# A cross-interaction recommender tower on eight cores: rectified steps summed by GpSimd, a far product moved, and a second set of warming matmuls

## The diff under test

Each step's y1 is rectified by ScalarE into `y1_plus` (into `acc1` for step 0), and GpSimd adds it to `acc1`. In the last step the three reduced tiles are rectified by ScalarE and TensorE sums `sum1` and the three by matmuls with the identity into one bank; ScalarE rectifies the last d's y1, and VectorE adds the two. One of the four far products (8 of 32 rows) is done by GpSimd ahead of the pair of (6, 3); the three of VectorE stand at new places. ScalarE reads y0 one bank earlier (`HIGH_Y0_AT`). Three warming matmuls (one of half the columns) wait for gathers, where there was one. Declarations of tiles and semaphores are left out below.

```diff
...
 FIRST_MM_AT = (2, 5)
-Y0_AT = (3, 2)
+Y0_AT, HIGH_Y0_AT = (3, 2), (3, 1)
 REDUCE_K = 7
-RELU_AT = (1, 3)
-Y1_AT = ((2, 5),)
-FAR_AT = ((0, 1), (0, 6), (1, 1), (1, 6))
-FAR = F // len(FAR_AT)
+RECTIFY_AT = (1, 4)
+ADD_BEFORE = 3
+FAR_AT = ((0, 1), (1, 1), (2, 1))
+FAR = F // (1 + len(FAR_AT))
...
+            def far_product():
+
+                pool.wait_ge(far_x_loaded, NDMA)
+                pool.wait_ge(y0_last_made, 1)
+                nc.gpsimd.tensor_tensor(far_z[:, 0:FAR, :], far_z[:, 0:FAR, :],
+                                        y0_last[:, :].unsqueeze(1).broadcast_to((P, FAR, P)),
+                                        ALU.mult).then_inc(far_z_by_pool, 1)
+
+            def add_1(q):
+
+                pool.wait_ge(y1_rectified, q + 1)
+                if q > 1:
+                    pool.wait_ge(acc1_made, q - 1)
+                nc.gpsimd.tensor_tensor(acc1[:, :, :], acc1[:, :, :], y1_plus[:, :, :], ALU.add).then_inc(acc1_made, 1)
+
...
                         product(q + 1, Z_AT.index(e))
+                    if 1 < q < QS - 1 and e == ADD_BEFORE:
+                        add_1(q - 1)
+                    if (q, e) == (QS - 2, DC - 1):
+                        far_product()
                     pair(q, e)
...
                     if (q, e) == (QS - 1, 1):
-                        pool.wait_ge(acc1_made, QS - 1)
+                        add_1(QS - 2)
+                        pool.wait_ge(acc1_made, QS - 2)
                         sum_over(acc1[:, :, :].rearrange("p e n -> p (e n)"), sum1, 2, sum1_made)
...
+            def rectify_last(r):
+
+                act.wait_ge(reduced, DC * (QS - 1) + r + 1)
+                nc.scalar.activation(y1_plus[:, r, :], y1[:, r, :], ACT.Relu).then_inc(y1_last_rectified, 1)
+
+            def rectify(q):
+
+                act.wait_ge(reduced, DC * (q + 1))
+                if q > 1:
+                    act.wait_ge(acc1_made, q - 1)
+                nc.scalar.activation((y1_plus if q else acc1)[:, :, :], y1[:, :, :], ACT.Relu).then_inc(y1_rectified, 1)
+
...
                 act.wait_ge(unit_done, NU * v)
+                if v == QS - 1:
+                    nc.scalar.activation(y0_last[:, :], ps_0[:, (DC - 1) * P:], ACT.Relu).then_inc(y0_last_made, 1)
                 nc.scalar.activation(yh[v % 2][:, :], ps_0[:, :], ACT.Relu).then_inc(yh_made, 1)
...
                                 rest_high_y0()
+                        if q and (e, k) == RECTIFY_AT:
+                            rectify(q - 1)
                         if q < QS - 1:
-                            if (e, k) == Y0_AT:
+                            if (e, k) == HIGH_Y0_AT:
                                 high_y0(q + 1)
-            act.wait_ge(rest_turned, 1)
-            nc.scalar.activation(rest_t[:, :], ps_rest[:, 0:P], ACT.Copy).then_inc(rest_copied, 1)
+            act.wait_ge(acc1_made, QS - 2)
+            rectify_last(0)
+            rectify_last(1)
+            act.wait_ge(y1_turned, 1)
+            nc.scalar.activation(y1_last_t[:, :], ps_y1[:, 0:P], ACT.Relu).then_inc(y1_last_made, 1)
+            rectify_last(2)
             for m in range(0, H1 // P, 2):
...
                 if e == 0 and q:
-                    dve.wait_ge(acc1_made, q)
+                    dve.wait_ge(y1_rectified, q)
                 dve.wait_ge(dve_taken, banks_before("D", q, e + 1))
...
-
-            def add_1(q):
-
-                dve.wait_ge(reduced, DC * (q + 1))
-                if q == 0:
-                    nc.vector.tensor_scalar(acc1[:, :, :], y1[:, :, :], 0.0, None, ALU.max).then_inc(acc1_made, 1)
-                else:
-                    dve.wait_ge(acc1_made, q)
-                    nc.vector.scalar_tensor_tensor(out=acc1[:, :, :], in0=y1[:, :, :], scalar=0.0, in1=acc1[:, :, :],
-                                                   op0=ALU.max, op1=ALU.add).then_inc(acc1_made, 1)
-
-            def add_last(y, made):
-
-                dve.wait_ge(sum1_made, made)
-                nc.vector.scalar_tensor_tensor(out=sum1[:, :], in0=y, scalar=0.0, in1=sum1[:, :],
-                                               op0=ALU.max, op1=ALU.add).then_inc(sum1_made, 1)
...
-                hs = slice(FAR * i, FAR * i + FAR)
+                hs = slice(FAR * (i + 1), FAR * (i + 2))
                 y0 = ps_0[:, (DC - 1) * P:].unsqueeze(1).broadcast_to((P, FAR, P))
...
                             reduce_h(q if e else q - 1, (e - 1) % DC)
-                        if (e, k) == RELU_AT and q:
-                            add_1(q - 1)
                         if q == 0 and e == 0:
...
                             far_product(FAR_AT.index((e, k)))
-                        if last and (e, k) in Y1_AT:
-                            r = Y1_AT.index((e, k))
-                            dve.wait_ge(reduced, DC * q + r + 1)
-                            add_last(y1[:, r, :], r + 1)
-
-
-            for r in range(len(Y1_AT), DC - 1):
-                if r == DC - 2:
-                    reduce_h(QS - 1, r)
-                dve.wait_ge(reduced, DC * (QS - 1) + r + 1)
-                add_last(y1[:, r, :], r + 1)
-            dve.wait_ge(y1_turned, 1)
-            dve.wait_ge(rest_copied, 1)
-            nc.vector.scalar_tensor_tensor(out=sum1_t[:, :], in0=ps_y1[:, 0:P], scalar=0.0, in1=rest_t[:, :],
-                                           op0=ALU.max, op1=ALU.add).then_inc(sum1_turned, 1)
+
+
+            reduce_h(QS - 1, DC - 2)
+            dve.wait_ge(y1_last_made, 1)
+            dve.wait_ge(rest_turned, 1)
+            nc.vector.tensor_tensor(sum1_t[:, :], ps_rest[:, 0:P], y1_last_t[:, :], ALU.add).then_inc(sum1_turned, 1)
...
-            def warm(n, to):
+            def warm(n, to, blocks=COLS // P):
                 for _ in range(n):
-                    nc.tensor.matmul(to[:, :], ident[:, :], ident[:, :].unsqueeze(1).broadcast_to((P, COLS // P, P)),
+                    nc.tensor.matmul(to[:, 0:blocks * P], ident[:, :], ident[:, :].unsqueeze(1).broadcast_to((P, blocks, P)),
                                      start=True, stop=True)
...
             warm(WARM, ps_0)
-            pe.wait_ge(gathered[1], NDMA * (GATHER_ENDS[1] - GATHER_ENDS[0]))
+            pe.wait_ge(gathered[0], NDMA * (GATHER_ENDS[0] - LOOKUPS))
+            warm(1, ps_0)
+            pe.wait_ge(gathered[2], NDMA * (GATHER_ENDS[2] - GATHER_ENDS[1]))
+            warm(1, ps_0, 2)
+            pe.wait_ge(gathered[-1], NDMA * (F - GATHER_ENDS[-2]))
             warm(1, ps_0)
...
                 turn_ahead(j)
-            pe.wait_ge(gathered[-1], NDMA * (F - GATHER_ENDS[-2]))
             turn_x(1)
...
+            a_last = banks_before("A", QS, 0)
             pe.wait_ge(w1_plain_loaded, NDMA)
             pe.wait_ge(acc0_made, QS)
+            pe.wait_ge(far_z_by_pool, 1)
             pe.wait_ge(far_z_made, len(FAR_AT))
...
-            a_last = banks_before("A", QS, 0)
             pe.wait_ge(mlp_loaded, MLP_LOADS * NDMA)
...
-            pe.wait_ge(sum1_made, DC)
+            pe.wait_ge(sum1_made, 1)
             pe.wait_ge(dve_taken, d_last - D_RING + 1)
-            nc.tensor.matmul(ps_rest[:, 0:P], sum1[:, :], ident[:, :], start=True, stop=True,
-                             is_transpose=True).then_inc(rest_turned, 1)
+            nc.tensor.matmul(ps_rest[:, 0:P], sum1[:, :], ident[:, :], start=True, stop=False)
+            for r in range(DC - 1):
+                pe.wait_ge(y1_last_rectified, r + 1)
+                ins = nc.tensor.matmul(ps_rest[:, 0:P], y1_plus[:, r, :], ident[:, :], start=False, stop=r == DC - 2)
+            ins.then_inc(rest_turned, 1)
...
```

More of the change, by code:

```diff
@@ L172, in build @@
         y1 = sb("y1", [P, DC, N])
+        y1_plus = sb("y1_plus", [P, DC, N])
         acc0 = sb("acc0", [P, COLS])
@@ L176, in build @@
         sum1 = sb("sum1", [P, N])
-        rest_t = sb("rest_t", [P, P])
         sum1_t = sb("sum1_t", [P, P])
@@ L200, in build @@
         w1_plain = sb("w1_plain", [P, F, N])
+        y0_last = sb("y0_last", [P, P])
+        y1_last_t = sb("y1_last_t", [P, P])
         zb = xs[0][:, :, :].rearrange("b j c -> b (j c)").rearrange("b (e j p) -> b e j p", e=DC, j=U0)
@@ L277, in build @@
         acc1_made = sem("acc1_made")
+        y1_rectified = sem("y1_rectified")
         sum0_made = sem("sum0_made")
@@ L281, in build @@
         rest_turned = sem("rest_turned")
-        rest_copied = sem("rest_copied")
         y1_turned = sem("y1_turned")
@@ L287, in build @@
         far_z_made = sem("far_z_made")
+        far_z_by_pool = sem("far_z_by_pool")
+        y0_last_made = sem("y0_last_made")
+        y1_last_made = sem("y1_last_made")
+        y1_last_rectified = sem("y1_last_rectified")
         sum1_turned = sem("sum1_turned")
```

## The computation

```python
# e: [1024, 32 fields, 32 d], gathered rows of 32 tables
def _cin_forward(x0, filters):                       # filters: [32*32, 128], [32*128, 128]
    prev, outs = x0, []
    for W in filters:
        z = einsum('bhd,bmd->bhmd', x0, prev).reshape(b, h * m, d)
        cur = relu(einsum('bpd,pn->bnd', z, W[0]))   # y0 first, then y1: [b, 128, d]
        prev = cur
        outs.append(cur)
    return sum(concatenate(outs, axis=1), axis=-1)   # summed over d: [b, 256]
h = concatenate([_cin_forward(e, (filter_0, filter_1)), dense_ctx], axis=1)
h = relu(h @ W_top1 + b_top1)
h = relu(h @ W_top2 + b_top2)
y = h @ W_top3
```

## The kernel as it stood

| what | value |
|---|---|
| time, median of 3 runs | 265.71 us (265.22 to 266.71) |
| time of the profiled execution | 266.36 us |
| span of its slowest core (core 7) | 264.5 us (all cores 260.8 to 264.5) |
| PE busy | 248.0 us (94%) |
| DVE busy | 214.0 us (81%) |
| POOL busy | 204.9 us (77%) |
| ACT busy | 174.5 us (66%) |
| mean granted TensorE clock, core 7 | 0.981 |

### Profiler output for the unedited kernel

The page is one execution under the profiler, slowest core; times in us unless marked ns, Lnnn a source line. Parts: engine busy times, 40 slices in busy tenths (PEclk is TensorE's granted clock), DMA queues, the critical chain, the costliest instruction groups (busy, mean ns, idle before and its releaser), DMA issues.

```text
span 264.5 us, 3690 instructions; the slowest of 8 cores (260.8 to 264.5 us)
## 1 busy us (share of the span) xinstructions
PE 248.0 (94%) x1060; PEld 184.9 (70%) x1060; DVE 214.0 (81%) x452; ACT 174.5 (66%) x600; POOL 204.9 (77%) x131
## 2 busy tenths in 40 slices
PE   7936799999999999999999999999999999998895
PEld 3817566766788578847885788478857884785894
DVE  6415584997899689977996899779977998699992
ACT  2603285864899389838983899389947984799402
POOL 5784292985599959995999599959995999579930
PEclk9975999999999999999999999999999999999999
DMA  6993039844000493039402400240000000000000
GB/s 169 287 307 125 4 92 287 270 138 158 0 0 1 105 284 151 0 87 272 178 1 57 163 2 0 71 147 1 2 1 0 0 0 4 1 0 1 2 0 0
DMA packets 8614, 22.28 MB, mean 84 GB/s; under 512 B 1473, under 2 KB 1730, under 8 KB 8210
## 3 DMA queue, kind: packets, MB, share of 16 engines
q1 hardware_dynamic: 8176, 21.84, 27.4%
q0 software_dynamic: 416, 0.21, 0.5%
q10 hardware_dynamic: 2, 0.00, 0.0%
HBM read 21.25 MB, written 0.80 MB: 83 GB/s over the span
## 4 chain that ended last, share of the span: by engine, by line
PE 79%; DVE 14%; issue 5%; ACT 1%; DMA 1%; DVEq 0%
PE ps_a L976 31%; PE ps_d L976 26%; PE ps L925 12%; DVE y L671 4%; DVE parts L659 3%; PE ps_a L1011 3%; PE ps_d L1011 2%; PE ps L943 1%; DVE xs L693 1%; DVE xs L756 1%; DVE looked L734 1%; DMA idx<-in_ids 1%; DVE acc L681 1%; DVE parts L649 1%; PE ps_d L1087 1%
## 5 line engine op out<-in xcount | busy, mean ns | idle before, releaser
L529 ACT ACTIVATE pools<-ps_a,rows 128x128 f32<-128x128 f32 x564 | 155.9, 381 | 49.8 <-PE ps_a L976 43.0
L449 POOL TENSOR_TENSOR paired_sum<-pools 128x1024 f32<-128x1024 f32 x31 | 74.1, 2391 | 28.1 <-ACT pools L529 28.1
L659 DVE SCALAR_TENSOR_TENSOR parts<-ps_d,rows,parts 128x128 f32<-128x128 f32 x304 | 82.1, 340 | 4.4 <-PE ps_d L976 1.9
L671 DVE TENSOR_REDUCE y<-parts 128x128 f32<-128x1024 f32 x31 | 61.7, 1991 | 0.0
L976 PE MATMUL ps_a<-wh,yh 128*128 128x512 f32 x141 | 54.9, 390 | 0.0
L976 PE MATMUL ps_a<-wl,yh 128*128 128x512 f32 x141 | 52.6, 391 | 0.4 <-ACT yh L569 0.4
L976 PE MATMUL ps_a<-wh,yl 128*128 128x512 f32 x141 | 52.5, 391 | 0.0
L976 PE MATMUL ps_d<-wh,yl 128*128 128x512 f32 x107 | 43.5, 406 | 0.8 <-DVE parts L659 0.5
L976 PE MATMUL ps_d<-wl,yh 128*128 128x512 f32 x107 | 42.1, 393 | 1.6 <-DVE parts L659 1.6
L976 PE MATMUL ps_d<-wh,yh 128*128 128x512 f32 x107 | 41.8, 391 | 0.0
L432 POOL TENSOR_TENSOR z<-xs,xp 128x1024 f32<-128x1024 f32 (+1 forms) x18 | 38.9, 2161 | 0.0
(11 more groups left out here) (105 smaller groups left out, 210.6 us busy)
## 6 DMA issues: line engine op xcount, KB each, us to landing
xs<-x_dram SPq DMA_DIRECT2D x28, 256.0 KB, 4.4
w_plain<-in_filter SPq DMA_DIRECT2D x1, 2048.0 KB, 11.2
looked<-x_last SPq DMA_DIRECT2D x1, 2048.0 KB, 12.0
xp<-x_dram SPq DMA_DIRECT2D x7, 256.0 KB, 3.2
parts<-in_filter SPq DMA_DIRECT2D x1, 1024.0 KB
parts<-in_filter SPq DMA_DIRECT2D x2, 512.0 KB
w<-in_w_top SPq DMA_DIRECT2D x2, 512.0 KB, 5.9
looked<-in_small_tables SPq DMA_DIRECT2D x1, 960.0 KB
```

The lines of the kernel that those rows point to most:

```text
L449: nc.gpsimd.tensor_tensor(paired_sum[:, :, :], pools[:, e % 2, 0:n, :], pools[:, e % 2, n:2 * n, :], ALU.add).then_inc(paired, 1)
L529: ins = nc.scalar.activation(pools[:, e % 2, HB * a + i, :], ps_a[number % A_RING][:, i * N:(i + 1) * N], ACT.Copy, scale=rows[:, x:x + 1])
L659: ins = nc.vector.scalar_tensor_tensor(out=parts[:, e, i, :], in0=bank[:, i * N:(i + 1) * N], scalar=rows[:, x:x + 1], in1=parts[:, e, i, ...
L671: nc.vector.tensor_reduce(y1[:, e, :], parts[:, e, 0:PART_UNITS, :].rearrange("p u n -> p n u"), AX.X, ALU.add).then_inc(reduced, 1)
```

## Measured

Faster: a run takes 1.2% less time than it did.

The changed kernel took 262.86 us (median of 10 runs, 261.44 to 263.19) against 265.81 us before (median of 10 runs). The medians differ by 2.95 us, or 1.1%. Every ratio here is taken over the executions that the chip's second, slower state did not touch (in the worst, of the change without the early read, one die ran at a granted clock of 0.82 to 0.87 and the time was 292.88 us), and can differ from the quotient of the printed medians by some 0.1%. For the change it is 0.9875, with a 95% interval of 0.9853 to 0.9897.

What follows compares the result with a forecast made beforehand. The prediction took TensorE to bound the middle and VectorE, then GpSimd, the tail. From 265.7 us it took 1.3 for the earlier top network and 0.1 for smaller waits: 264.3 us, range 263.0 to 266.0.

Steps and rivals of the forecast that it cites:

- TensorE bounds the middle, so time freed on VectorE is worth nothing there.: Steps 1 to 6: TensorE waits only 2.2 us for VectorE's takes in the whole kernel, so VectorE's freed time gains nothing.
- the gain can only come from the tail: Whole kernel: all gain was expected behind the middle steps, with the top network starting 1.3 us earlier, near 257.5.
- VectorE is the last link and will no longer be late; GpSimd then becomes the limit.: Tail: VectorE began the last reduction 1.9 us after GpSimd's merge; relieved of work, it would leave GpSimd as the limit.
- TensorE, no longer held for 1.6 us, also finishes its banks and the 32 plain matmuls earlier.: Near the end: TensorE's single 1.6 us wait for VectorE would go, so its banks and plain matmuls finish earlier.
- The last pair starts 1.0 to 1.3 us later, and the reduction ends 0.9 us earlier.: Last step: GpSimd's added add delays its last pair to near 249.4; the reduction ends at 256.4 instead of 257.29.
- An add of 1.3 us and a product of 2.4 us fit into GpSimd's idle time.: GpSimd before the pairs at 229.95 and 235.01: 3.7 us of added work fits into 4.05 us free.
- The rival of an overfull GpSimd: Six steps: late GpSimd sums stall each some 0.3 us, tail gains nothing, 267.5 us; chance of over 0.5% slower 0.14.
- Three hops instead of four take 1.1 us instead of 1.48.: Between last reduction and top network: rectify, sum, add take about 1.1 us; add, turn, copy, add took 1.48 us.
- I count nothing for the warming matmuls at the start.: Kernel start: the warming matmuls fill time in which TensorE waits for the rows, so no gain was counted.

## Afterwards

### Why the prediction missed the size of the gain

The main cause of the measured gain is the smallest part of the change: ScalarE reads y0 one bank earlier. Before, VectorE stood idle for up to 1.60 us in each step until that read was done, then came late to its banks, and TensorE found a bank still full. With the early read put alone into the old kernel the time fell from 265.69 to 263.45 us; with one more warming matmul in the tail it was 262.35 us, against 263.01 us for the whole change and 265.87 us for the kernel before on the same chip. The whole change without the early read took 264.91 us, against 265.69 us before. Leaving ScalarE's read where it was and letting VectorE take one more bank before its own work on y0 gave the same shorter steps (26.49 us), so it is VectorE's idle wait that cost the time there.

**"TensorE bounds the middle, so time freed on VectorE is worth nothing there."** Half right. Freed time is indeed worth nothing there: with VectorE's adds moved away but the late read kept, five steps took 133.91 us, against 133.98 us before. But the step "the gain can only come from the tail" failed. It rested on TensorE's matmul row, which showed 2.2 us of waits for VectorE's takes in the whole kernel. The row of the weight loads shows 6.6 us in ten waits: one of about 0.40 us in each of the first seven steps, besides two in the first step that the change left and one of 2.04 us in the last step. Without the short ones a step takes 26.49 us instead of 26.80, which makes 1.8 us up to the last step (0.31 + 1.51). The forecast put the early read at nothing without giving a reason.

The Trainium skill says in "Perfetto Trace Analysis", section "Identifying the Most-Contended Engine", that matmul busy time is a poor measure of how near TensorE is to its limit, since matmuls are pipelined, and that the weight loads' busy share is a better one. The trace agrees: the matmuls' busy time hardly moved, 248.0 to 248.5 us, while the span fell by 3.4 us; the weight loads rose from 70% to 72% of the span, in part because there are more of them (1071 instead of 1060 recorded).

**"VectorE is the last link and will no longer be late; GpSimd then becomes the limit."** Right. The last reduction waited 4.37 us for GpSimd's sums and began 0.10 us after them, where it was 1.9 us late before.

**"TensorE, no longer held for 1.6 us, also finishes its banks and the 32 plain matmuls earlier."** Right for the whole change, but not by the cause that was given. In it the plain matmuls began 2.50 us earlier. With VectorE relieved and the late read kept, that wait only moved: TensorE waited 1.35 us for VectorE's last far product, and the plain matmuls began 0.84 us earlier. With the early read alone they began 2.64 us earlier. There VectorE reached its add of 128x512 (the step's y1 into the sum, still on VectorE) 0.18 us ahead of a GpSimd sum and took 0.77 us for it, instead of starting inside that sum and taking 1.89 us.

**"The last pair starts 1.0 to 1.3 us later, and the reduction ends 0.9 us earlier."** Mis-sized. The "pair" is GpSimd's last sum of 128x1024. Measured from the start of the last group of y0 matmuls, so that the shorter steps don't count, it started 0.37 us later (29.10 us, 28.73 before) and the reduction ended 1.47 us earlier (36.17, 37.64). The forecast had already taken the 0.34 us of idle time off GpSimd's added 1.3 us. What it lacked are two terms of 0.3 us: the chain in front also began 0.3 us earlier (21.43 us, 21.70 before), and a GpSimd sum of 128x512 in it took 1.30 us instead of 1.60, which it had taken while VectorE's add was still running at its start.

**"An add of 1.3 us and a product of 2.4 us fit into GpSimd's idle time."** Right. The second GpSimd sum behind them began 15.08 us after the start of the last y0 matmuls, 15.36 before, with 0.31 us of idle time left. The rival of an overfull GpSimd that stalls every step by 0.3 us did not occur; the steps are shorter.

**"Three hops instead of four take 1.1 us instead of 1.48."** Mis-sized: from the reduction's end (254.08) to the top network (255.42) it took 1.34 us, so 0.14 us was saved and not 0.4.

**"I count nothing for the warming matmuls at the start."** Right as far as the times show: with the old head the changed kernel took 261.90 us (ratio 0.9865, that of the whole change 0.9875).

The sum was 1.4 us and the measurement 2.95 us. The profiled span fell by more than the median, by 3.4 us, of which the last step and what follows it gave 1.66 us (2.50 - 0.89 + 0.05), against 1.3 forecast; the missing part is the steps' 1.8 us, less 0.08 us for a later first bank. That the tail came near its forecast was partly luck. The forecast gave it to VectorE's relief, but counted to the start of the top network, the relief without the early read gave 0.84 us, and the early read without the relief gave 1.92 us (37.20 instead of 39.12), more than the 1.61 us of both together.

What the other parts of the change give is small and of another kind. In the last step they removed 0.84 us of TensorE's time if the read stays late. Beside the early read they removed nothing from it (26.11 us, 25.97 with the read alone), but they put four matmuls in place of one there and leave shorter waits before the top network (0.62 and 0.45 us). With the early read alone TensorE waited 1.04 and 0.76 us there, the granted clock fell to the lower level (1.2 GHz) for part of the top network on four of eight cores (a mean of 0.61 over its 4.4 us), and it took 1.5 us more. One warming matmul in that wait did the same service: the clock stayed at 1.00 and the network took 5.6 to 5.8 us on all eight cores. Why the clock fell on four cores and not on the other four, at the same waits, stays open.

### What to carry to other kernels

Look for stalls of TensorE in the weight loads' row and in the distance between starts, since a drawn matmul hides a delay shorter than its overlap (here 0.16 us: 0.39 us long, 0.23 us apart). A small wait that returns in every step adds up: here 0.3 us a step came to 1.8 us, about as much as the one wait of 1.60 us in the last step. When an engine waits for another one's read of a shared buffer, move that read to the front, or let the waiting engine do its next independent piece: both brought the same 26.49 us a step here. Look then at what the earlier or later order meets further on: the second way lost its gain in the last step, where VectorE's add began inside a GpSimd sum and took 2.60 us. After shortening the chain that feeds a small dense tail, check the granted clock in that tail on all cores: here 0.7 us more of waiting in front of the top network (1.04 and 0.76 us, 0.32 and 0.76 before) cost another 1.5 us in it on four cores.

### What the runs showed of the hardware

An operation of VectorE with both inputs in SBUF took longer when GpSimd's sum of 128x1024 was already running, as if it waited for that sum. The same add of 128x512 took 0.77 us when it began 0.18 us ahead of the sum (which then took 2.85 us instead of 2.4), 1.89 us in the kernel before, where it began 1.07 us into the sum, and 2.60 us with VectorE's work on y0 moved back, where it began 0.34 us into it. In both late cases it ended some 0.55 us behind the sum. The small add of 128x128 took 0.29 us alone and 1.80 us when it began 0.70 us into such a sum. This agrees with the Trainium skill, "SBUF — State Buffer", section "SBUF: two separate sides": the pair of ports that the two engines share is an exclusive lock for a whole instruction, and the loser blocks.

The granted clock fell within the kernel's last 20 us in two kernels: with VectorE's work on y0 moved back, after a single wait of 2.24 us (0.55 from 242.5 to 246.0 us, beginning 0.9 us behind the wait, with matmuls starting 0.43 instead of 0.23 us apart), and with the early read alone, after waits of 1.04 and 0.76 us with one matmul of 0.33 us between them (0.61 over the next 4.4 us). Each time it fell on four of the eight cores, though all eight waited as long (2.20 to 2.24 us, and 1.00 to 1.06 and 0.76 us). It did not fall in the kernel before after a wait of 1.60 us (1.00 from 245 to 250 us).
